# State-space steps reordered, two convolution taps moved into the projection, one turn fewer between two feed-forwards

**Trace summary.** One profiled execution on the slowest core, in us unless ns is written; L12 is line 12 of the kernel. 1 busy time (PEld: TensorE's weight loads), 2 busy tenths in 40 slices (PEclk: granted clock), 3 DMA queues, 4 the chain that ended last, 5 costly groups with the idle time before them and its releaser, 6 DMA issues. The chain is left out here.

```text
span 459.8 us, 8771 instructions; the slowest of 8 cores (449.9 to 459.8 us)
## 1 busy us (share of the span) xinstructions
PE 359.9 (78%) x3089; PEld 235.6 (51%) x3089; DVE 363.3 (79%) x721; ACT 277.1 (60%) x602; POOL 199.2 (43%) x282
## 2 busy tenths in 40 slices
PE   1766787887567679999888797685687799999965
PEld 1442654646454346666545464352355566666643
DVE  1489679898769788999987978874799799999861
ACT  2312235453466768888797449757769766865531
POOL 2340426444245656776574325432136334563220
PEclk9957789999655989999989798788899999999997
DMA  6770000000000000000000000000000000000000
GB/s 112 171 210 2 0 3 1 4 1 1 2 0 0 2 1 1 2 1 1 2 1 1 0 2 0 2 0 0 2 0 8 18 23 3 25 23 24 24 24 24
DMA packets 9614, 8.31 MB, mean 18 GB/s; under 512 B 1873, under 2 KB 9314, under 8 KB 9570
## 3 DMA queue, kind: packets, MB, share of 16 engines
q1 hardware_dynamic: 9570, 7.74, 6.8%
HBM read 5.64 MB, written 2.10 MB: 17 GB/s over the span
## 5 line engine op out<-in xcount | busy, mean ns | idle before, releaser
L1226 PE MATMUL banks<-gateT,f_xT 128*128 128x192 f16 (+1 forms) x384 | 75.6, 348 | 31.4 <-ACT f_xT L1327 31.4
L1164 POOL TENSOR_TENSOR f_t<-f_t,f_inverse 128x960 f32<-128x960 f32 (+2 forms) x38 | 60.5, 1593 | 85.9 <-DVE f_inverse L1586 85.7
L1226 PE MATMUL banks<-upT,f_xT 128*128 128x512 f16 (+1 forms) x384 | 68.5, 319 | 0.0
L1226 PEld LDWEIGHTS banks<-gateT,f_xT 128*128 128x128 f16 x384 | 36.5, 106 | 62.4 <-ACT f_xT L1327 37.0
L1556 DVE SCALAR_TENSOR_TENSOR f_total<-f_magic,f_t 128x960 f32<-128x960 f32 (+2 forms) x38 | 39.3, 1034 | 24.9 <-ACT f_magic L1337 24.8
L1226 PEld LDWEIGHTS banks<-upT,f_xT 128*128 128x128 f16 x384 | 34.2, 101 | 17.1
L1529 DVE TENSOR_REDUCE f_scale<-f_t 128x60 f32<-128x960 f32 (+2 forms) x38 | 37.6, 990 | 4.0 <-ACT f_t L1368 1.5
L1571 DVE SCALAR_TENSOR_TENSOR f_on_grid<-f_magic,f_total 128x960 f16<-128x960 f32 (+2 forms) x38 | 37.9, 998 | 0.6
L1521 DVE SCALAR_TENSOR_TENSOR f_t<-banks,units,f_silu 128x704 f32<-128x704 f32 x32 | 28.1, 878 | 10.8 <-ACT f_silu L1356 10.7
L1327 ACT ACTIVATE f_xT<-banks 128x512 f16<-128x512 f16 x32 | 18.9, 589 | 27.0 <-PE banks L1220 27.0
L1337 ACT ACTIVATE f_magic<-f_t 128x960 f32<-128x960 f32 (+2 forms) x38 | 33.2, 873 | 3.0 <-POOL f_t L1164 2.7
(11 more groups left out here) (191 smaller groups left out, 870.5 us busy)
## 6 DMA issues: line engine op xcount, KB each, us to landing
x_res<-L_attn_a_x SPq DMA_DIRECT2D x4, 512.0 KB, 10.5
out<-x_res SPq DMA_DIRECT2D x8, 256.0 KB, 2.2
w_rows<-L_ffn_w_down SPq DMA_DIRECT2D x1, 704.0 KB, 13.0
w_rows<-L_ffn_w_gate SPq DMA_DIRECT2D x1, 640.0 KB, 10.7
w_rows<-L_ffn_w_up SPq DMA_DIRECT2D x1, 640.0 KB, 11.5
w_qkg<-L_attn_a_Wq SPq DMA_DIRECT2D x1, 128.0 KB, 4.1
w_qkg<-L_attn_a_Wk SPq DMA_DIRECT2D x1, 128.0 KB, 4.6
w_qkg<-L_attn_a_Wg SPq DMA_DIRECT2D x1, 128.0 KB, 4.8
```

What stands on the lines that cost most here:

```text
L1164: nc.gpsimd.tensor_tensor(t, t, broadcast(inverse[:, blocks].unsqueeze(2), [P, count, QBLOCK]), ALU.mult).then_inc(t_ready, 1)
L1226: last = nc.tensor.matmul(out[:, first:end], xT[:, n % 2, c], w[:, side, wc, first:end], start=j == 0, stop=j == len(passes) - 1)
```

**Starting point.**

- time, median of 3: 466.63 us (461.46, 466.63, 467.81)
- profiled execution, its own time: 461.72 us
- its span on the slowest core: 459.8 us
- spans of the 8 cores: 449.9 to 459.8 us, granted clock 0.896 to 0.921
- busy: TensorE, VectorE, ScalarE, GpSimd: 359.9, 363.3, 277.1, 199.2 us
- first and last reciprocal of the loop (38 of them): 138.5 and 443.6 us
- one exponential, logarithm, decay, square of a unit (ScalarE): 0.63, 0.63, 0.80, 0.80 us
- idle of GpSimd's multiply until the reciprocal came: 85.7 us

**Reference program.**

```python
x = x + attention(layernorm(x))            # gated linear attention
x = x + ffn(layernorm(x))                  # fp4 block-quantized, H 256, I 704
x = x + selective_ssm(layernorm(x))
x = x + ffn(layernorm(x))                  # the same weights again

def selective_ssm(x):                      # x: (B, 1024, 256), N = 16, K = 4 taps, E = 2
    xc   = depthwise_conv(x, conv_w, pad=1) + conv_b       # along the sequence, last position zero
    proj = xc @ Win + b_in
    delta, B_in, C = proj[:, :, :16], mean_over_E(...), mean_over_E(...)
    A  = -exp(A_log); dA = softplus(delta) * A; A_bar = exp(dA)
    B_bar = where(|A| < eps, 1 + dA/2 + dA*dA/6, (A_bar - 1)/A) * B_in
    h = scan(h = A_bar * h + B_bar)
    return (C * h) @ Wout + b_out

def ffn(x):
    q = fp4_quant_dequant                  # blocks of 16, scale = max|x| / 6
    h = silu(q(x) @ q(w_gate).T) * (q(x) @ q(w_up).T)
    return q(h) @ q(w_down).T
```

**Patch.** GAP goes from 3 to 2. In each unit the logarithms move one turn on, into the turn of the decays, whose table of Silu is then loaded by hand right behind them; the table of logarithms is loaded at the end of the turn before. The third and fourth tap are no longer added on VectorE: their weights are multiplied into two more copies of the projection weights, and TensorE multiplies these with the shifted input. The normalization of a state-space tile on ScalarE, and its transposition on TensorE, come later, and the copy of the scales (high) earlier.

```diff
-    GAP = 3
+    GAP = 2
...
-    PROJECT_STEP = START
-    TAP_STEP = [step - 1 for step in PROJECT_STEP]
-    LOG_STEP = [step + 1 for step in PROJECT_STEP]
+    FIRST_TAP_STEP = [step - 2 for step in START]
+    NEAR_STEP = [step - 1 for step in START]
+    FAR_STEP = START
+    LOG_STEP = FAR_STEP
     SOFT_STEP = [step + 1 for step in LOG_STEP]
...
# TensorE, one turn
                 transpose_h(h, 0, HT_FIRST)
+            state_space_far(k)
...
                 wait_some(pe, h_ready, through(x - 1))
-                state_space_transpose(k)
                 project(x, gateT, gate_ps, BANK, inter)
                 project(x, upT, up_ps, 0, edge).then_inc(gate_done, 1)
-            else:
-                state_space_transpose(k)
+            state_space_transpose(k)
...
-            state_space_project(k)
+            state_space_near(k)
...
+        def shifted(u, c, tap):
+
+            s, first = u // 2, u % 2 * HALF + tap
+            return s_normT[:, s, c, first:first + HALF]
...
-                pe.wait_ge(conv_step, FOLDS * (u + 1))
+                pe.wait_ge(conv_step, DC * (u + 1))
+                pe.wait_ge(s_normT_ready, last_tile[u] + 1)
...
                 for c in range(DC):
-                    last = nc.tensor.matmul(s_ps, ssm.w_mean[:, c], s_conv[:, u % 2, c],
-                                            start=c == 0, stop=c == DC - 1)
+                    nc.tensor.matmul(s_ps, ssm.w_mean[:, c], s_conv[:, u % 2, c], start=c == 0, stop=False)
+                for c in range(DC):
+                    nc.tensor.matmul(s_ps, w_far[:, 0, c], shifted(u, c, 2), start=False, stop=False)
+
+        def state_space_far(k):
+            if k in FAR_STEP:
+                u = FAR_STEP.index(k)
+                for c in range(DC):
+                    last = nc.tensor.matmul(s_ps, w_far[:, 1, c], shifted(u, c, 3), start=False, stop=c == DC - 1)
                 last.then_inc(projected, 1)
...
# ScalarE, one turn, behind the activation that writes magic
+            state_space_logarithms(k)
+            state_space_normalize(k - 1)
             state_space_projections(k)
+            state_space_decays(k)
             state_space_evict(k)
...
-            state_space_decays(k)
             n = k - 2
...
                 nc.scalar.activation(silu[:, p], gate_ps, ACT.Silu, scale=units[:, 0:1]).then_inc(silu_ready, 1)
+            if slot_live(k):
...
+                nc.scalar.activation(high[:, p, s], broadcast(scale[:, p, s].unsqueeze(2), [P, s.stop - s.start, 2]),
+                                     ACT.Identity).then_inc(high_ready, 1)
+            first_tap(k)
...
-            state_space_logarithms(k)
...
-            if k in LOG_STEP:
-                u = LOG_STEP.index(k)
-
-                nc.scalar.preload_act_table_set("natural_log_exp_and_others")
+            if k in SOFT_STEP:
+                u = SOFT_STEP.index(k)
                 act.wait_ge(evacuated, u + 1)
...
                 nc.scalar.activation(taylor, soft, ACT.Square, scale=square_scale[:], bias=square_bias[:]).then_inc(taylor_ready, 1)
+                nc.scalar.preload_act_table_set("silu_and_others")
...
             feed_forward(k)
-            state_space_normalize(k)
-            first_tap(k)
+            if k in LOG_STEP:
+                nc.scalar.preload_act_table_set("natural_log_exp_and_others")
...
# VectorE
+            for tap in (2, 3):
+                for c in range(DC):
+                    nc.vector.tensor_scalar(w_far[:, tap - 2, c], ssm.w_mean[:, c], ssm.tap[:, c, tap:tap + 1], None,
+                                            ALU.mult).then_inc(s_far_ready, 1)
...
-            if k in SOFT_STEP:            # from ahead of the scales to behind the sum total
-                nc.vector.scalar_tensor_tensor(soft, s_ps[DELTA], b_neg[:], soft, ALU.max, ALU.add).then_inc(soft_ready, 1)
...
-                for tap in range(1, TAPS):
-                    for c in range(DC):
-                        wait_some(dve, conv_step, FOLDS * u + (tap - 2) * DC + c + 1)
-                        sums = s_conv[:, h, c, 0:cols]
-                        nc.vector.scalar_tensor_tensor(sums, s_normT[:, s, c, h * HALF + tap:h * HALF + tap + cols],
-                                                       ssm.tap[:, c, tap:tap + 1], sums, ALU.mult, ALU.add).then_inc(conv_step, 1)
+                for c in range(DC):
+                    sums = s_conv[:, h, c, 0:cols]
+                    nc.vector.scalar_tensor_tensor(sums, s_normT[:, s, c, h * HALF + 1:h * HALF + 1 + cols],
+                                                   ssm.tap[:, c, 1:2], sums, ALU.mult, ALU.add).then_inc(conv_step, 1)
```

More of the change, by code:

```diff
@@ L1043, in feed_forwards_and_state_space @@
     s_conv = sb("s_conv", [P, 2, DC, HALF])
+    w_far = sb("w_far", [P, 2, DC, rows])
     soft, decay, taylor, b_bar = (before.quantizer.w[0:N, i * HALF:(i + 1) * HALF] for i in range(4))
@@ L1067, in feed_forwards_and_state_space @@
         sem("s_bias_step"))
+    s_far_ready = sem("s_far_ready")
     s_bn_ready, s_stats, s_eps_ready, s_rstd_ready, s_shift_ready, s_norm_ready = (
@@ L1080, in feed_forwards_and_state_space @@
     W_STEPS, A_STEPS, BIAS_STEPS = 5, 11, 3
-    FOLDS = (TAPS - 1) * DC
+    FAR_WEIGHTS = 2 * DC
     SCAN_STEPS = 4
@@ L1298, in state_space_transpose, with state_space_near @@
                 last.then_inc(s_T_done, 1)
-        def state_space_project(k):
-            if k in PROJECT_STEP:
-                u = PROJECT_STEP.index(k)
+        def shifted(u, c, tap):
+            s, first = u // 2, u % 2 * HALF + tap
+            return s_normT[:, s, c, first:first + HALF]
+        def state_space_near(k):
+            if k in NEAR_STEP:
+                u = NEAR_STEP.index(k)
                 if u == 0:
                     pe.wait_ge(s_w_ready, 1)
+                    pe.wait_ge(s_far_ready, FAR_WEIGHTS)
                     pe.wait_ge(before.y_ready, before.groups)
-                pe.wait_ge(conv_step, FOLDS * (u + 1))
+                pe.wait_ge(conv_step, DC * (u + 1))
+                pe.wait_ge(s_normT_ready, last_tile[u] + 1)
                 wait_some(pe, gated_ready, u)
                 for c in range(DC):
-                    last = nc.tensor.matmul(s_ps, ssm.w_mean[:, c], s_conv[:, u % 2, c],
-                                            start=c == 0, stop=c == DC - 1)
+                    nc.tensor.matmul(s_ps, ssm.w_mean[:, c], s_conv[:, u % 2, c], start=c == 0, stop=False)
[6 more added lines that the diff above has]
+                    last = nc.tensor.matmul(s_ps, w_far[:, 1, c], shifted(u, c, 3), start=False, stop=c == DC - 1)
                 last.then_inc(projected, 1)
@@ L1356, in feed_forward @@
                 nc.scalar.activation(silu[:, p], gate_ps, ACT.Silu, scale=units[:, 0:1]).then_inc(silu_ready, 1)
+            if slot_live(k):
+                act.wait_ge(scale_ready, slots_through(k))
+                wait_some(act, parts_ready, slots_through(k - 2))
+                s = slot_blocks(k)
+                nc.scalar.activation(high[:, p, s], broadcast(scale[:, p, s].unsqueeze(2), [P, s.stop - s.start, 2]),
+                                     ACT.Identity).then_inc(high_ready, 1)
+            first_tap(k)
             n = k + 2
@@ L1434, in state_space_decays @@
                 nc.scalar.activation(taylor, soft, ACT.Square, scale=square_scale[:], bias=square_bias[:]).then_inc(taylor_ready, 1)
+                nc.scalar.preload_act_table_set("silu_and_others")
         def first_tap(k):
-            if k in TAP_STEP:
-                u = TAP_STEP.index(k)
+            if k in FIRST_TAP_STEP:
+                u = FIRST_TAP_STEP.index(k)
                 s, h, cols = u // 2, u % 2, half_cols(u)
-                act.wait_ge(s_normT_ready, last_tile[u] + 1)
+                act.wait_ge(s_normT_ready, (u + 1) * per_half)
                 wait_some(act, projected, u - 1)
@@ L1535, in feed_forward @@
                                                ALU.mult, ALU.add).then_inc(y_added, 1)
-            if k in SOFT_STEP:
[L1537 to L1540, removed]
-                nc.vector.scalar_tensor_tensor(soft, s_ps[DELTA], b_neg[:], soft, ALU.max, ALU.add).then_inc(soft_ready, 1)
             if now:
@@ L1545, in feed_forward @@
                                                ALU.max).then_inc(scale_ready, 1)
-            fold_taps(k)
+            second_tap(k)
             scan(k)
@@ L1557, in feed_forward @@
                                                ALU.max, ALU.add).then_inc(summed, 1)
+            if k in SOFT_STEP:
+                u = SOFT_STEP.index(k)
+                dve.wait_ge(log_ready, u + 1)
+                if u == 0:
+                    dve.wait_ge(s_bias_step, BIAS_STEPS)
+                nc.vector.scalar_tensor_tensor(soft, s_ps[DELTA], b_neg[:], soft, ALU.max, ALU.add).then_inc(soft_ready, 1)
             if i is not None:
@@ L1586, in feed_forward, with second_tap @@
```

(16 more changed lines are left out.)

**Effect.** The kernel now needs 1.4% more time.

The change made the kernel slower: 469.12 us against 466.17 us (medians of 20 runs each), ratio 1.0137 with a 95% interval of 1.0111 to 1.0163. (The medians are over all runs; the ratio leaves out the slow ones, in which a whole die ran at a lower clock or which took over 1.5% more than the kernel's fastest, and as the kernel before had more of these, the ratio lies further from 1 than the medians do.) The forecast was 457.6 us.

What follows compares the result with a forecast made beforehand. No engine was taken to bound the kernel alone; in full turns TensorE and VectorE are both nearly full, handing work over through ScalarE. 6 + 6 - 4 + 1 = 9 us saved gave 457.6 us, range 448 to 468.

Steps and rivals of the forecast that it cites:

- VectorE's gain and TensorE's loss would nearly cancel: In each unit's fold and projection: VectorE saves 3.0 us, TensorE gets 3.9 us more; gain put at 1.5 us a unit, 6 us.
- half of the matmuls as hidden in TensorE's wait for the copy of x transposed: Half the extra matmuls stand where TensorE waits, 31.4 us over 32 turns, about 1 us each; the rest at a turn's end.
- One thin turn removed: Between the feed-forwards: one turn of 8.2 us goes, 1.5 to 3 us come back, 6 us taken as saved.
- The merged columns: The removed thin turn's columns, merged into a neighbour, were to bring back some 1.5 to 3 us of its 8.2 us.
- the window of ten us: Thin turns between the feed-forwards: all engines have slack, VectorE busy 4.75 us and TensorE 4.53 us of ten.
- ScalarE's packed turn: Exponential, logarithm, decay, square and table load together ahead of second copy of h transposed and Silu: 1 us a unit, 4 lost.
- its shorter wait for GpSimd's shift: At the turn's end ScalarE no longer waits for GpSimd's shift: perhaps 1 us saved in all.
- The forecast for all but the taps: Thin turn removed 6 us saved, ScalarE's operations standing together 4 us lost, no wait for GpSimd's shift 1 us saved.
- The strongest way to the other side: ScalarE's turn costs about 3.5 us and extra matmuls their full 3.9 us a unit: 476 us; chance of over 2% slower 0.12.

**Why the prediction was wrong.**

A turn is one pass of the loop, 7 to 15 us; the middle stretch is from turn 10 to the end of the four state-space units, measured between two of VectorE's reciprocals, and its figures are medians over the cores.

The main cause: two convolution taps moved from VectorE to TensorE, into turns in which TensorE has no time left. With both taps back on VectorE and all else of the change kept, the middle stretch fell from 180.1 to 171.0 us, 9.1 us, and the kernel took 458.44 us, against 469.12 us for the changed kernel and 465.7 us for the kernel before beside it. The opposite test agrees: the kernel before with the taps moved in the same way, and its order and gap kept, took 471.02 us, and its stretch rose by 7.9 us, from 174.8 to 182.7.

- That VectorE's gain and TensorE's loss would nearly cancel, with 1.5 us gained on each unit, 6 us in all: this is the step that failed, in sign. In the middle stretch the taps on TensorE cost 9.1 us, 2.3 us a unit. The sizes were near: 3.8 us of f32 matmuls more a unit (15.1 us in all; forecast 3.9), 2.7 us of VectorE less (forecast 3.0). What failed is the exchange. I took half of the matmuls as hidden in TensorE's wait for the copy of x transposed, about 1 us in each turn. That was a mean over turns: a full turn of 7.34 us had TensorE busy for 7.10, and moving the taps in the kernel before shortened these waits by only 1.5 us in all (31.6 to 30.1 us, core 5). Leaving out only the third tap's matmuls brought back 5.7 us of 7.5, and leaving out only the fourth's 5.5 of 7.6, so about three quarters of either lies on the path. Nor did the 1.5 us follow from its own terms: 3.0 us of VectorE less 3.9 of TensorE, with 1 us of it hidden, leave 0.1 us a unit.
- What VectorE's fold of the two taps costs is an estimate, as no run left out both: if the two halves add, leaving out both would bring 11.2 us, while giving the work back to VectorE brought 9.1, so the fold costs about 2 us over four units. VectorE had little more time left than TensorE in a full turn (0.55 us against 0.24); why its fold costs so much less was not measured by itself. The traces show only that the turn with the fold takes 11.4 us and the next 7.0 (8.8 and 10.1 with the taps on TensorE), with the one projection left hidden beneath it. There the fold also stands one turn earlier than in the kernel before, and what this place is worth was not measured either.
- One thin turn removed, 6 us: it brought 2.1 us in the middle stretch (182.2 us with the third turn put back, 180.1 without), and nothing in the kernel's time (469.48 against 469.12 us). The merged columns were priced, but not that the state-space units keep their turn numbers and now meet fuller turns of the second feed-forward: three turns of the third unit took 30.6 us instead of 27.0. Nor was the turn whose length was priced, 8.2 us, one of the thin ones: on that core, in the kernel before, the three turns between the feed-forwards took 8.9, 8.7 and 5.9 us, and the window of ten us that was taken to show their slack lies just behind them.
- ScalarE's packed turn costs 1 us a unit, and its shorter wait for GpSimd's shift saves 1 us in all: the mechanisms were right, the balance was not. The packed turn took 12.2 us against 9.1, with TensorE waiting 1.79 us for the second copy of h transposed and VectorE 1.37 us for the Silu. But the wait for the shift had been 4.15 us in the next turn alone. With the taps on VectorE, the packed turn and the two behind it took 31.3 us (12.2, 11.5, 7.6), against 32.0 before (9.1, 11.7, 11.2). With the taps on TensorE and the third turn kept, the new order brought 0.5 us of the stretch. With the taps on VectorE, order and shorter gap together gained 3.8 us in the stretch (171.0 against 174.8 us) and 7.3 us between the medians of the kernel's time, in which the slowest cores count (171.2 against 178.2 us in the stretch). How much of it is the order was not measured by itself. The forecast for all but the taps, 6 - 4 + 1 = 3 us, came near this by luck: the turn brought a third of its 6 us, and the order did not cost the 3 us that it was to cost.
- The strongest way to the other side, 476 us, named the full price of the matmuls, three quarters of which was the real loss, and the packed turn, which was no net loss. The kernel came to 469.12 us, above the range by 1.1 us. It did stay within 2% of the kernel before, which had a chance of 0.42, but a kernel slower by one per cent lay outside the range.

VectorE's idle time would have misled. The trace of the changed kernel shows VectorE waiting 3.20 us for magic, which ScalarE writes behind a copy that waits for TensorE. With magic ahead of that copy the wait vanished from its turn (10.1 to 7.0 us) and came back in the next one (10.0 to 13.1 us) as a wait for the Silu; the kernel stayed at 468.19 us. So the place of magic in ScalarE's list only decided where the wait was seen.

The new matmuls are in f32, and that makes them dear; no run tried the taps in f16. Two f32 matmuls with 512 columns took 1.78 us until the next began, six in f16 with 512 columns 1.30 us, so one in f32 takes 0.89 us and one in f16 0.22. The Trainium skill states in "FP8 and Floating Point Precision", section "TensorE Precision Notes", that true FP32 goes through the array in 4 passes; the trace agrees, with a ratio of 4.1. VectorE folds the same 512 columns for one tap and half of the channels in 0.68 us (2.73 us for four).

**What to carry to other kernels.**

When two engines are both nearly full and hand work to each other, price a move of work by what the engine has left in the very turns that get it, and not by its idle time as a mean over all turns: 3.8 us of matmuls a unit replaced 2.7 us of VectorE and cost 2.3 us net. A wait that a trace shows downstream of a full engine can move elsewhere when the list is reordered, as here; leaving out a half of the new work showed the price instead. Before a pipeline is shortened by one turn, look at what else is pinned to turn numbers and which fuller turns it will meet.

**What the runs showed of the hardware.**

Two things, one of TensorE's clock and one of ScalarE's tables. In the kernel before, three of eight cores took 178.2 us for the middle stretch and five 174.0 to 174.9 us. Core 7 belongs to the three. Its window from 238 to 241 us (busy us and instructions of TensorE, its weight loads, VectorE, ScalarE, GpSimd, then the granted clock, DMA share and GB/s):

```profile
238.00:241.00 3.00, 1.97 (x5) 0.74 (x6) 1.52 (x5) 2.77 (x5) 1.73 (x4) 0.60 0.01 3
```

The timeline of TensorE there, with the wait ahead of six matmuls:

```profile
239.03 2.74 PE L1226 MATMUL banks<-gateT,f_xT 128*128 128x512 f16 x6 [2.20 <-ACT f_xT L1327]
```

The granted clock was 0.60 in the mean of this window, between the two levels of 0.5 and 1.00 (1.2 and 2.4 GHz). On core 5 the same wait lasted 2.21 us, and the same six matmuls took 1.47 us:

```profile
234.49 1.47 PE L1226 MATMUL banks<-gateT,f_xT 128*128 128x512 f16 x6 [2.21 <-ACT f_xT L1327]
```

So the same wait can end at 1.2 GHz or at 2.4 GHz. This one place makes 1.3 us of the 3.4 between the two groups of cores; the rest was not traced. The changed kernel, whose longest wait of TensorE there is 1.79 us, had a granted clock of 1.00 on all eight cores from 217 to 256 us. The Trainium skill describes this gate in "TensorE: Matmul & The Clock Gate", section "What's actually happening": activity releases the throttle, and the default state is throttled. The trace agrees as far as it goes: behind a wait the same matmuls took 2.74 us on one core and 1.47 on another.

A table load took 1.28 us, and the next activation began 1.29 us after it started (234.40 to 235.69 us on core 5 of the changed kernel). The Trainium skill gives in "ScalarE: Activation LUTs", section "What ACT_TABLE_LOAD costs", about 1283 ns for the load, which agrees, and about 1380 ns of drain on top, which these rows do not show: the activation before the load ended where it began (234.39 and 234.40), and the next began 1.29 us later. Here the measurement decides, and a switch cost 1.29 us.
